# A fused graph network kernel whose first stage runs its edge network in pairs of row blocks

**Trace summary.** The page is one execution under the profiler, slowest core; times in us unless marked ns, Lnnn a source line. Parts: engine busy times, 40 slices in busy tenths (PEclk is TensorE's granted clock), DMA queues, the critical chain, the costliest instruction groups (busy, mean ns, idle before and its releaser), DMA issues. The chain is left out here.

```text
span 2324.8 us, 36679 instructions
## 1 busy us (share of the span) xinstructions
PE 2009.6 (86%) x11260; PEld 1282.9 (55%) x11261; DVE 1487.1 (64%) x2475; ACT 1132.9 (49%) x2297; POOL 769.2 (33%) x642
## 2 busy tenths in 40 slices
PE   7898999999997837999977697999999999980997
PEld 2444444444444736777743245777344777540997
DVE  2189999999996775333349785776373777437011
ACT  5777777777774413555533214675002666110332
POOL 6188887777770012444455000000000000001453
PEclk8989999999998957999988798999999999985998
DMA  6566565555551423878548113000013100330894
GB/s 162 168 163 161 156 159 152 156 154 155 156 156 55 106 86 115 260 256 264 197 134 209 38 43 116 22 22 1 18 44 97 50 22 1 113 119 27 225 276 91
DMA packets 201109, 285.14 MB, mean 123 GB/s; under 512 B 118212, under 2 KB 129607, under 8 KB 196910
## 3 DMA queue, kind: packets, MB, share of 16 engines
q0 software_dynamic: 100800, 146.17, 23.0%
q1 hardware_dynamic: 100206, 137.67, 19.9%
HBM read 233.52 MB, written 49.84 MB: 122 GB/s over the span
## 5 line engine op out<-in xcount | busy, mean ns | idle before, releaser
L566 POOL DMA_INDIRECT p_s<-node_table,e_src_rows x320 | 464.4, 1451 | 135.6 <-issue 94.8
L2059 PE MATMUL g_psO<-g_h,g_ring 125*125 125x257 f32 x1600 | 372.5, 388 | 19.8 <-DVE g_ring L2191 10.3
L2059 PEld LDWEIGHTS g_psO<-g_h,g_ring 125*125 125x125 f32 x1600 | 296.7, 190 | 92.2 <-DVE g_stage L2185 26.6
L704 PE MATMUL p_psW<-e_w,p_hid 64*125 64x512 f32 x640 | 275.8, 654 | 49.5 <-ACT z L581 27.0
L623 DVE TENSOR_TENSOR g_b<-z,p_s 125x1536 f32<-125x1536 f32 x160 | 273.6, 1750 | 0.0
L581 ACT ACTIVATE z<-p_psW 125x512 f32<-125x512 f32 x320 | 187.0, 584 | 148.5 <-PE p_psW L704 136.2
L712 PE MATMUL p_psM<-g_b 125*32 125x384 f32 x648 | 247.3, 529 | 10.9 <-DVE p_key L685 4.7
L716 PE MATMUL p_psM<-g_b 125*32 125x256 f32 x648 | 217.7, 420 | 0.0
L715 PE MATMUL p_psM<-g_b 125*32 125x256 f32 x648 | 209.6, 408 | 0.0
L714 PE MATMUL p_psM<-g_b 125*32 125x256 f32 x648 | 193.0, 425 | 0.0
L586 ACT ACTIVATE p_of<-e_node_ids,z 125x314 bf16<-125x314 f16 x320 | 176.2, 551 | 5.6 <-PE p_psC L721 2.9
(11 more groups left out here) (365 smaller groups left out, 3789.5 us busy)
## 6 DMA issues: line engine op xcount, KB each, us to landing
p_ring<-in_L_ffn_weights SPq DMA_DIRECT2D x32, 1025.0 KB
slot_rows<-p_y POOLq DMA_DIRECT2D x70, 256.0 KB
p_w1s<-in_L_ffn_w SPq DMA_DIRECT2D x16, 1024.0 KB
g_a<-in_L_ffn_w SPq DMA_DIRECT2D x16, 1024.0 KB
hidden<-g_b SPq DMA_DIRECT2D x40, 250.0 KB, 3.3
p_hid<-hidden SPq DMA_DIRECT2D x160, 62.5 KB
g_rb<-receiver_rows SPq DMA_DIRECT2D x16, 610.4 KB
p_s<-node_table,e_src_rows POOLq DMA_INDIRECT x320
```

The source lines that it names most:

```text
L566: pool.indirect_dma_start(s[:, g % 4, c, :, :].rearrange("p k u -> p (k u)"), None, node_table, bass.IndirectOffsetOnAxis(ap=src_rows[:, g ...
L704: nc.tensor.matmul(psW[c % 2][0:P, :], hid[part, b, c // 2, :], w4[part, :], start=True, stop=True)\
L2059: last = nc.tensor.matmul(psO[0:P, j, 0:HW], ring[:, i % RING, j * P:(j + 1) * P], h[:, s, hd, :], start=s == 0, stop=s == T - 1)
```

**Starting point.**

| what | us |
|---|---|
| measured time, median of 3 | 2317.54 |
| the profiled execution, span | 2324.8 |
| TensorE busy in the whole span | 2009.6 |
| ScalarE busy in the whole span | 1132.9 |
| first matmul of the first stage starts | 9.51 |
| last Silu of the first stage ends | 104.64 |
| first load of the next stage is issued | 108.47 |

**Task.**

```
h = edge_feats                                  # 40000 x 8
for W in (W_mlp1, W_mlp2, W_mlp3):              # 8x64, 64x64, 64x64
    h = 1.679177 * silu(h @ W / sqrt(W.shape[0]))
x0, x1 = lin(x[:, :128], W_up0), lin(x[:, 128:], W_up1)   # x is layer-normed first
tpw = h @ W_mlp4 / sqrt(64)                     # then products with x0[sender], x1[sender], summed by receiver
```

**Modification.** The unit of work becomes a pair of blocks, 20 pairs in all, each over two neighbouring banks of a six-bank PSUM array, so three pairs are in flight. In step k TensorE runs the third layer of pair k-2, the second layer of pair k-1 and the first layer of pair k, and ScalarE runs one Silu of 128 x 2 x 500 for each. The node tiles stand in steps 10 to 19, one to a step, and VectorE copies them out of PSUM, between its normalizing and its work on the tables; the scaling of `w4` moves to VectorE too. Each pair has one store to `hidden`. Half of the loads of the first weight and all of the second and third are issued by ScalarE, and TensorE waits for the latter one step later. The small tables leave behind the store of pair 12 and come back behind that of pair 14.

```diff
     B = 4
     ITER = G // 2 // B
-    LEAD = 4
+    PAIRS = 2 * ITER
+    STEPS = PAIRS + 2
+    NODES_FROM = 10
+    ROOT_AT = 9
+    TABLE_OUT = 12
...
-        psT = pb("psT", [128, 4, P])
+        psT_bank = pb("psT", [128, 512])
+        psT = psT_bank[:, 0:4 * P].rearrange("p (j n) -> p j n", j=4)
+        psN = psT_bank[:, 4 * P:4 * P + 1]
         psU = pb("psU", [128, 4, 128])
-        psN = pb("psN", [128, 1])
-        psH = [pb(f"psH{b}", [128, EG]) for b in range(B)]
+        psH = pb("psH", [128, 6, 512])
...
-        def tiles_after(i):
-
-            return [2 * (i - LEAD), 2 * (i - LEAD) + 1] if LEAD <= i < LEAD + T // 2 else []
+        def tile_of(k):
+
+            return k - NODES_FROM if NODES_FROM <= k < NODES_FROM + T else None
+
+        def banks(n):
+
+            return slice(2 * (n % 3), 2 * (n % 3) + 2)
+
+        assert NODES_FROM + T <= STEPS
 
         with nc.Block() as block:
             @block.sync
             def _(sp):
                 def load(i):
                     if i >= EB:
-                        sp.wait_ge(mm1, (i - EB + 1) * B)
+                        sp.wait_ge(mm1, 2 * (i - EB + 1))
                     for b in range(B):
                         sp.dma_start(ea[32 * b:32 * b + 16, i % EB, :], ea8[i * B + b]).then_inc(ea_in[i % EB], 16)
 
-                for half in range(2):
-                    sp.dma_start(w2h[HID * half:HID * half + HID, :], w_mlp[1]).then_inc(w_in, 16)
-                    sp.dma_start(w3h[HID * half:HID * half + HID, :], w_mlp[2]).then_inc(w_in, 16)
                 sp.wait_ge(wz, 1)
-                for b in range(B):
+                for b in (0, 1):
                     for k in range(2):
                         sp.dma_start(w1q[32 * b + 8 * k:32 * b + 8 * k + 8, HID * k:HID * k + HID], w_mlp[0])\
-                          .then_inc(w_in, 16)
+                          .then_inc(w1_in, 16)
                 for i in range(EB):
                     load(i)
 
-                for i in range(ITER):
-                    if i + EB < ITER:
+                for n in range(PAIRS):
+                    i, pair = n // 2, n % 2
+                    if pair == 0 and i + EB < ITER:
                         load(i + EB)
-                    for b in range(B):
-                        sp.wait_ge(h3_ok, i * B + b + 1)
-                        sp.dma_start(hidden[(i * B + b) * 128:(i * B + b) * 128 + 128, :], h3[:, b, :])\
-                            .then_inc(h3_out[b], 16)
-                    if i == LEAD + 1:
+                    sp.wait_ge(h3_ok, n + 1)
+                    sp.dma_start(hidden[n * 256:(n + 1) * 256, :].rearrange("(b p) e -> p b e", b=2),
+                                 h3[:, 2 * pair:2 * pair + 2, :]).then_inc(h3_out[pair], 16)
+                    if n == TABLE_OUT:
                         sp.wait_ge(tab_ok, 1)
                         sp.dma_start(steps, tabi[:]).then_inc(tab_out, 16)
                         sp.dma_start(bases.rearrange("(g o) -> g o", o=1), ext[:, 0:1]).then_inc(tab_out, 16)
-                    if i == LEAD + 2:
+                    if n == TABLE_OUT + 2:
                         sp.wait_ge(tab_out, 32)
                         sp.dma_start(tables.table[:], steps.unsqueeze(0)).then_inc(table_in, 16)
                         sp.dma_start(tables.base[:], bases.partition_broadcast(128)).then_inc(table_in, 16)
-                for b in range(B):
+                for b in range(2):
                     sp.wait_ge(h3_out[b], 16 * ITER)
 
...
-                for t in range(T):
+                def normed(t):
                     nc.vector.tensor_scalar(xn[:, t, :], xs[:, t, :], mv[:, t, 0:1], rstd[:, t:t + 1],
                                             ALU.subtract, ALU.mult).then_inc(xn_ok, 1)
+
+                def node_tile(t):
+                    v.wait_ge(xt_mm, t + 1)
+                    if t >= 2:
+                        v.wait_ge(us_mm, t - 1)
+                    nc.vector.tensor_copy(xt[:, t % 2, :, :], psT).then_inc(xt_ok, 1)
+                    for n in (2 * t + 2, 2 * t + 3):
+                        if n < T:
+                            normed(n)
+                    v.wait_ge(us_mm, t + 1)
+                    if t >= 2:
+                        v.wait_ge(us_out[t % 2], 16 * (t // 2))
+                    nc.vector.tensor_scalar(us[:, t % 2, :], psU[0:P, :, :].rearrange("p j n -> p (j n)"),
+                                            float(MUL) ** -0.5, None, ALU.mult).then_inc(us_ok, 1)
+
+                normed(0)
+                normed(1)
 
...
+                node_tile(0)
+                node_tile(1)
                 v.wait_ge(cum_mm, 1)
                 tick(nc.vector.tensor_scalar(tab[:, 1:2], length[:], 1.0, None, ALU.add))
-                n = tick(nc.vector.tensor_copy(tab[:, 2:3], psN[0:G, :]))
-                tick.wait(n)
+                nc.vector.tensor_copy(tab[:, 2:3], psN[0:G, :]).then_inc(cum_read, 1)
+                v.wait_ge(cum_read, 1)
+                tick.wait()
                 n = tick(nc.vector.tensor_scalar(tab[:, 3:4], length[:], tab[:, 2:3], 1.0, ALU.add, ALU.add))
                 tick.wait(n)
                 nc.vector.tensor_copy(tabi[:, 1:TAB], tab[:, 1:TAB]).then_inc(tab_ok, 1)
 
...
+                node_tile(2)
+                node_tile(3)
+                v.wait_ge(xn_ok, T)
                 v.wait_ge(all_in, 16 * 5)
                 v.wait_ge(ids, 7)
+                tick(nc.vector.tensor_scalar(tables.w4[:], tables.w4[:], SILU_GAIN / 8.0, None, ALU.mult))
...
+                for t in range(4, 7):
+                    node_tile(t)
                 v.wait_ge(table_in, 32)
                 n_rel = tick(nc.vector.tensor_tensor(scratch[:], dst_rows[:],
...
+                node_tile(7)
...
+                node_tile(8)
...
+                node_tile(9)
...
-                def first_layer(i):
-                    pe.wait_ge(ea_in[i % EB], 64 * (i // EB) + 64)
-                    for b in range(B):
-                        if i:
-                            pe.wait_ge(h3_ok, (i - 1) * B + b + 1)
-                        nc.tensor.matmul(psH[b][:], w1q[32 * b:32 * b + 16, :], ea[32 * b:32 * b + 16, i % EB, :],
-                                         start=True, stop=True).then_inc(mm1, 1)
-
-                def next_layer(i, w, h, h_ok, mm):
-
-                    for pair in range(B // 2):
-                        for b in (2 * pair, 2 * pair + 1):
-                            pe.wait_ge(h_ok, i * B + b + 1)
-                            for half in range(2):
-                                to = half if b % 2 == 0 else 1 - half
-                                last = nc.tensor.matmul(psH[b][HID * to:HID * to + HID, :], w[HID * half:HID * half + HID, :],
-                                                        h[HID * half:HID * half + HID, b, :], start=True, stop=True)
-                            last.then_inc(mm, 1)
+                def first_layer(n):
+                    i, pair = n // 2, n % 2
+                    if pair == 0:
+                        pe.wait_ge(ea_in[i % EB], 64 * (i // EB) + 64)
+                    if n >= 3:
+                        pe.wait_ge(h3_ok, n - 2)
+                    for b in range(2):
+                        at = 32 * (2 * pair + b)
+                        last = nc.tensor.matmul(psH[:, 2 * (n % 3) + b, 0:EG], w1q[at:at + 16, :],
+                                                ea[at:at + 16, i % EB, :], start=True, stop=True)
+                    last.then_inc(mm1, 1)
+
+                def next_layer(n, w, h, h_ok, mm):
+
+                    pe.wait_ge(h_ok, n + 1)
+                    for b in range(2):
+                        for half in range(2):
+                            to = half if b == 0 else 1 - half
+                            last = nc.tensor.matmul(psH[HID * to:HID * to + HID, 2 * (n % 3) + b, 0:EG],
+                                                    w[HID * half:HID * half + HID, :],
+                                                    h[HID * half:HID * half + HID, 2 * (n % 2) + b, :],
+                                                    start=True, stop=True)
+                    last.then_inc(mm, 1)
 
                 def node_rows(t):
                     pe.wait_ge(xn_ok, t + 1)
                     if t >= 1:
                         pe.wait_ge(xt_ok, t)
+                    if t == 2:
+                        pe.wait_ge(cum_read, 1)
                     nc.tensor.transpose(psT[:, 0, :], xn[:, t, 0:MUL], ident[0:P, 0:P])
                     for m in range(3):
                         last = nc.tensor.transpose(psT[:, 1 + m, :], xn[:, t, MUL + m:D:3], ident[0:P, 0:P])
                                                 start=True, stop=True)
                     last.then_inc(us_mm, 1)
 
-                pe.wait_ge(w_in, 16 * 12)
-                for i in range(ITER):
-                    first_layer(i)
-                    if i == LEAD:
+                pe.wait_ge(w1_in, 16 * 8)
```

(100 more changed lines are left out.)

**Outcome.** New time over old: 1.0027, so close to no change.

The changed kernel took 2325.47 us (median of 20 runs, 2321.08 to 2333.01) against 2319.51 us for the kernel before in 20 runs (2311.57 to 2325.74). The ratio is 1.0027, with a 95% interval of 1.0019 to 1.0034: slower by some 6 us, where 2309 us was forecast. The profiled execution of the changed kernel has a span of 2324.2 us.

A forecast was written before the change was run, and what follows sets the result against it. Before, TensorE-ScalarE turns bound iterations without tiles; with tiles TensorE was nearly full. Summing 48 us, tile steps to 91, 4 for tables and 4 for last steps ended the stage near 99, not 104.6; 8 us off gave 2309 us (2298 to 2321).

The forecast's parts named there:

- the wait for the small tables: VectorE between tiles 6 and 7: now holds tile 7's copy and with it TensorE, by perhaps 4 us.
- the tile steps: First stage, ten steps with a node tile: about 4.3 us each, TensorE nearly full, reaching 91 us from 48.
- joining two Silus gains little: ScalarE: four single Silus take 2.02 us, 1.01 us for two; one instruction of 1024 columns takes 1.06 us.
- the first ten steps: First stage before the tiles: start near 9 us, ten steps of 3.1 us and some 8 us of shared transfers reach 48.
- The wait for stores of hidden rows: First stage before the tiles: these stores share the transfers with the node loads, for some 8 us.
- a pair's first layer costs 0.69 us: TensorE: about 0.69 us, beside 0.96 us for each other layer and an estimated 1.7 us for a tile.
- The two last steps: End of the first stage, after the node tiles: they add 4 us, so the stage ends near 99 us.
- the way to slower: Waits lower TensorE's clock in about half the tile steps, some 4 us each, giving 2332 us; slower by over 0.3%: 0.12.

**Why the prediction was wrong.**

The forecast was 8 us faster, 2309 us in a range of 2298 to 2321; the kernel became some 6 us slower, 2325.47 us against 2319.51, a ratio of 1.0027 (1.0019 to 1.0034). In the forecast the first stage ended near 99 us; in the trace its last Silu ends at 113.80 us, and some 12 us of the difference lie in the ten steps with a node tile.

The main cause is that VectorE, which now copies the node tiles out of PSUM for TensorE, also waits for transfers and does other work between those copies. Two such places stand in its order, and TensorE stops behind both. By the trace the larger is the wait for the small tables, which return by DMA, ahead of the copy of tile 7: it cost 3.9 us in its own step and 2.2 us in the next, which TensorE began at a granted clock of 0.54. With the table work put behind the last tile, these two steps went from 15.52 to 9.41 us, and the kernel from 2325.47 to 2321.81 us. The second cause is that the first layer runs two blocks at a time instead of four, which costs 0.35 to 0.45 us in each step; with that alone put right, the kernel took 2320.70 us. With the first layers of two pairs issued together and the table work last, the kernel took 2318.62 us, as before the change (2318.72); with VectorE's work on the sender indices taken out from between the tiles as well it took 2314.53 us, 0.9986 of the kernel before (0.9976 to 0.9996). So the change lost its time in the order of the instructions, at the tile steps, and not in the next stage: from its first load to the end the traces show 2207.0 us for the change and 2205.6 us for the fastest variant. By the medians the two single edits cannot be ranked: their ratios to the kernel before, 1.0016 and 1.0011, have overlapping intervals. All edits together are clear of the change, 0.9986 against 1.0027.

Step by step:

- That joining two Silus gains little was right: the joined one takes 1003 ns, and two single ones in a row took 1.07 us, or 1.01 us as half of four.
- That the first ten steps, those without a tile, reach 48 us was nearly right in total (49.4 us) by luck and not in its parts: the start came at 6.37 us and not near 9, so these steps took 43 us where 39 were forecast. The wait for stores of hidden rows and the lower clock behind it cost about 6.8 us where 8 were forecast. What the sum left out is that the first steps ran at half speed, with 11.46 to 16.97 us, 5.5 us, between two first layers, where 45.17 to 48.38 us, 3.2 us, was usual later; the first three steps took 6.2 us more than three usual ones.
- That a pair's first layer costs 0.69 us was wrong. It was taken as half of the 1.38 us that four blocks took, but those four lie in four row groups of the array, 32 rows apart, and ran side by side. Two blocks take 1.04 us and four, with no wait, 1.05 us, so a step with a tile takes 4.70 us and not 4.3, and all ten cost 4 us more; with that alone put right, the forecast's sum ends at 103 us instead of 99, near the 104.64 us of before. The Trainium skill, page "TensorE: Matmul & The Clock Gate", section "Why this matters for your kernels", says that products over few rows, put into different row groups, run side by side, four of them 3.07 times as fast. The trace agrees in kind: four blocks took 1.05 us as one set, against 2 x 1.04 us as two pairs.
- That the wait for the small tables holds tile 7 and TensorE was right in kind. It was put at 4 us; the wait itself cost 3.9 us, and the lower clock behind it, which the sum left out, 2.2 us more.
- Two more terms were missing. VectorE's work on the sender indices holds tile 4 by 1.2 us. The first tile step takes 57.52 - 48.38 = 9.14 us, 4.4 more than the others, since ScalarE loads the tables of its square root and of Silu again (47.35 to 50.24 us). The kernel before had that one too, with 62.87 - 49.40 = 13.47 us for an iteration of 8.71, so it makes the sum wrong and not the kernel slower.
- Together the tile steps took 10 x 4.70 + 4.4 + 1.2 + 6.1 = 58.7 us, where the forecast had 43 + 4 = 47. The two last steps took 108.30 to 113.80, 5.5 us for 4.
- The forecast of the way to slower, waits that bring TensorE to its lower clock, named the right mechanism. It took about one step and 2.2 us, not half of the steps, and had only a small chance (0.12 for slower by over 0.3%); most of the loss was the waits themselves and the longer steps.

What stays open is how the 6 us of the median divide: the stage of the profiled execution ends 9.2 us later, and the part before the first tile is done moves by up to 3.8 us between kernels with the same TensorE instructions there. That movement goes with the clock. In the three profiled executions whose granted clock was 0.50 to 0.55 from 30 to 40 us, behind the wait for the stores, that part ended at 57.52 to 59.36 us; in the two with 0.81 and 0.82 it ended at 55.37 and 55.57 us.

**What to carry to other kernels.**

When a copy that TensorE waits for moves to another engine, read that engine's whole order and ask what it waits for in front of each copy; a wait that held up nobody before is then on the path. Price a small matmul with the set that it runs in, and not as a share of a larger set: splitting four row groups into two pairs made each pair cost as much as the four. Two activations that already run back to back gained under 0.1 us by being one.

**What the runs showed of the hardware.**

The slow beginning has no fixed end. First layers of a pair take 2.04 us at half speed and 1.11 us at full speed. TensorE's timeline of the changed kernel, and below it that of the kernel with the table work behind the last tile:

```profile
16.97 2.04 PE L418 MATMUL p_psH<-p_ea,p_w1q 16*128 16x500 f32 x4
...
22.21 1.11 PE L418 MATMUL p_psH<-p_ea,p_w1q 16*128 16x500 f32 x4
```

```profile
16.86 1.11 PE L415 MATMUL p_psH<-p_ea,p_w1q 16*128 16x500 f32 x4
```

Both run the same instructions up to there and start at 6.37 and 6.36 us, yet one is slow for some 5 us longer. The three kernels with the first layers of two pairs together, which start at 6.34 to 6.47 us, were at full speed by 16.07 to 17.64 us. The kernel before starts at 9.51 us; there the second layer of two pairs took 4.08 us at 12.19 us and 2.24 us at 20.82 us. So in four of the five kernels with the earlier start full speed came earlier too, and in the changed kernel's trace it did not; why is open. The granted clock is given as 1.00 from 10 to 20 us in all six, so in that stretch the length of the passes tells what the clock's column does not.

At tile 4 the same wait is dearer where it is longer. Behind waits of 1.14 and 1.13 us TensorE kept a granted clock of 1.00, and the next first layer took 1.11 us; behind waits of 2.05 and 2.04 us, in the two kernels with the first layers of two pairs together and the index work unmoved, the granted clock fell to 0.50 and 0.51 for the step behind it, and that layer took 2.05 us.
